# New orders in the fill and at the end of attention, and the experts' sums in four row tiles, in a one-layer tower with soft mixture of experts

### What is the reference?

```python
def reference(x, types, tok_table, pos_table, type_table, gamma, beta,
              Wq, Wk, Wv, Wo, phi, scale, w1, b1, w2, b2):   # x 16x128, D = 192, 12 heads of 16
    h = layernorm(tok_table[x] + pos_table[x] + type_table[types]) * gamma + beta
    a = layernorm(h)
    q, k, v = a @ Wq, a @ Wk, a @ Wv
    h = h + causal_linear_attention(taylor2(q), taylor2(k), v) @ Wo
    xn = l2norm(layernorm(h), axis=2)
    logits = einsum('bmd,dn->bmn', xn, scale * l2norm(phi, axis=0))      # 64 experts
    d, c = softmax(logits, axis=1), softmax(logits, axis=2)
    xs = einsum('bmd,bmn->bnd', xn, d)                                   # one slot per row and expert
    y = gelu(einsum('bnd,ndh->bnh', xs, w1) + b1)                        # w1 64x192x768
    y = einsum('bnh,nhd->bnd', y, w2) + b2                               # w2 64x768x192
    return h + einsum('bnd,bmn->bmd', y, c)
```

### What was edited?

In the fill, the four loads of Wv go from SP's queue to ACT's, and PE does the third couple's position rows, the filler matmuls (two in place of three) and the first transposition ahead of its waits for b1 and for the projection weights. At the couples' end, PE, DVE and ACT take couple 7's norm, transposition and logits ahead of couple 6's dispatch and slots; ACT loads the GELU table after the last slots. w2 of the ninth pair is loaded into a buffer of its own once the last slots are full, and DVE copies it to its place after group 0. The result of w2 is permuted by two matmuls with a 0/1 matrix so that four blocks of 32 rows hold the four blocks of batch rows; the sum is then 16 matmuls of 32 rows of contraction, issued to four row tiles and four PSUM banks in turn, and `wide` has 4 in place of 16 blocks. In the last group, half of the hidden rows are added in PSUM by PE and copied out by ACT, the other half added by DVE, and four stores of two couples each replace eight.

```diff
@@ fill: queues and PE's order
-            for n, w in enumerate((wq, wk, wv)):
-                load_rows(sp, lambda j: w_a[:, j, n * D:(n + 1) * D], lambda q: w_b[q, n * D:(n + 1) * D], w, wqkv_loaded)
+            load_projection(sp, 0, wq)
+            load_projection(sp, 1, wk)
...
             act.preload_act_table_set("natural_log_exp_and_others")
+            act.wait_ge(tok_landed[0][J - 1], 16)
+            load_projection(act, 2, wv)
             first_power(0)
...
+            pe.wait_ge(emb_used, 1)
+            position_rows(2)
+            keep_busy(3, 4 * P, 2)
+            turn_xa(0)
             pe.wait_ge(b1_loaded, 16)
             for t in range(KT2):
                 ins = turn(pe, psum[:, XB + 1, t * NE:(t + 1) * NE], b1_sb[0:NE, t:F:KT2], NE)
             ins.then_inc(b1_turned, 1)
             pe.wait_ge(wqkv_loaded, 16 * 12)
             pe.wait_ge(pad_ready, 1)
-
-            pe.wait_ge(emb_used, 1)
-            position_rows(2)
-            keep_busy(3, 4 * P, 3)
-            turn_xa(0)
@@ couples' end: PE
             weigh(LAST, 0)
+            turn_dispatch(LAST - 2)
             weigh(LAST, 1)
             turn_y(LAST, 0)
             turn_y(LAST, 1)
-            turn_dispatch(LAST - 2)
             slots(LAST - 2)
             turn_yn(LAST)
+            keep_busy(3, 2 * P)
             project_out(LAST)
             turn_xn(LAST - 1)
             logits(LAST - 1)
-            keep_busy(3, 4 * P)
-            turn_dispatch(LAST - 1)
-            slots(LAST - 1)
+            keep_busy(3, 4 * P, 2)
             turn_xn(LAST)
             keep_busy(3, 2 * P)
             logits(LAST)
-            keep_busy(0, 4 * P, 2)
+            turn_dispatch(LAST - 1)
+            slots(LAST - 1)
             turn_dispatch(LAST)
             slots(LAST)
@@ couples' end: DVE
             dispatch_norm(LAST - 2)
+            add_attention(LAST - 1)
...
-            dispatch_max(LAST - 1)
-            dispatch_norm(LAST - 1)
             finish_norms(NC, None, LAST)
             centre_router(LAST)
-            dispatch_max(LAST)
-            dispatch_norm(LAST)
+            for c in (LAST - 1, LAST):
+                dispatch_max(c)
+                dispatch_norm(c)
@@ couples' end: ACT
             copy_xnt(LAST - 1)
+            chain_power(NC)
             stash(LAST - 1)
-            chain_power(NC)
+            copy_xnt(LAST)
             dispatch_exp(LAST - 1)
+            stash(LAST)
             copy_dispatch(LAST - 1)
+            dispatch_exp(LAST)
+            copy_dispatch(LAST)
             copy_slots(LAST - 1)
-            copy_xnt(LAST)
-            stash(LAST)
-            dispatch_exp(LAST)
-
-            act.preload_act_table_set("gelu_and_others")
-            copy_dispatch(LAST)
...
+            act.preload_act_table_set("gelu_and_others")
             act.dma_start(b2_rows, b2).then_inc(b2_loaded, 16)
@@ the ninth pair's w2: SP, DVE
             load_w2(7, 7)
+            sp.wait_ge(xs_full, NC)
+            sp.dma_start(ahead_w2, w2_pairs[SLOTS]).then_inc(ahead_w2_loaded, 16)
...
+                if g == 0:
+                    dve.wait_ge(ahead_w2_loaded, 16)
+                    dve.wait_ge(w2_used, 1)
+                    dve.tensor_copy(w2_slot(0), ahead_w2).then_inc(w2_loaded[0][0], 16)
@@ the sums: PE
+            def permute(g):
+                if g == 0:
+                    pe.wait_ge(perm_ready, 8)
+                pe.wait_ge(y_taken, g + 1)
+                for e in range(2):
+                    ins = mm(psum[:, 4, 0:D], perm[:, e, :], y_in[:, e * D:(e + 1) * D], e == 0, e == 1)
+                ins.then_inc(permuted, 1)
+
+            def rows_under(g, n):
+                pe.wait_ge(added, g * NC)
+                mm(psum[:, sum_bank(g, n), 0:J * D], ident,
+                   hidden[:, J * couple(n):J * (couple(n) + 1), :].rearrange("p j d -> p (j d)"), True, False)
...
-                    for j in range(J):
-                        ins = mm(psum[:, bank, j * D:(j + 1) * D], wide[:, J * c + j, :], y_sb[g % 2], j == 0, True)
-                    ins.then_inc(combined, 1)
+                for half in range(2):
...
                     for j in range(J):
+                        for q in range(4):
+                            n = 4 * half + q
+                            under = g == NG - 1 and at_end(n, True)
+                            r = slice(32 * q, 32 * (q + 1))
+                            ins = mm(psum[:, sum_bank(g, n), j * D:(j + 1) * D], wide[r, J * half + j, :],
+                                     y_sb[g % 2][r, :], j == 0 and not under, True)
+                    ins.then_inc(combined, 4)
@@ the sums: DVE, ACT
-                dve.tensor_tensor(wide, weight_rows[:, g:g + 1, :].to_broadcast([P, B, S]),
-                                  batch_of_row.unsqueeze(2).to_broadcast([P, B, S]), ALU.mult).then_inc(spread_ready, 1)
+                dve.tensor_tensor(wide, weight_rows[:, g:g + 1, :].to_broadcast([P, 4, S]),
+                                  bb_of_row.unsqueeze(2).to_broadcast([P, 4, S]), ALU.mult).then_inc(spread_ready, 1)
...
-                dve.wait_ge(y_low, g + 1)
-                dve.copy_predicated(y_sb[u], odd.to_broadcast([P, D]), psum[:, 4, D:2 * D]).then_inc(y_ready, 1)
...
-                act.copy(y_sb[u], psum[:, 4, 0:D]).then_inc(y_low, 1)
+                act.copy(y_in, psum[:, 4, 0:2 * D]).then_inc(y_taken, 1)
+            keep_y(NG - 1)
+            for n in range(NC):
+                if at_end(n, True):
+                    act.wait_ge(combined, (NG - 1) * NC + 4 * (n // 4 + 1))
+                    act.copy(hidden[:, couple(n) * J:(couple(n) + 1) * J, :],
+                             psum[:, sum_bank(NG - 1, n), 0:J * D].rearrange("p (j d) -> p j d", j=J))\
+                        .then_inc(finished, 1)
@@ the stores: SP
-            for c in range(NC):
-                sp.wait_ge(added, (NG - 1) * NC + c + 1)
-                sp.dma_start(out[J * c:J * (c + 1)].rearrange("b m d -> m b d"),
-                             hidden[:, J * c:J * (c + 1), :]).then_inc(out_stored, 16)
+            for half in range(2):
+                for scalar in (True, False):
+                    c = couple(4 * half + (0 if scalar else 2))
...
+                    sp.dma_start(out[J * c:J * (c + 2)].rearrange("b m d -> m b d"), hidden[:, J * c:J * (c + 2), :])\
+                        .then_inc(out_stored, 16)
```

More of the change, by code:

```diff
@@ L31 @@
 EARLY_SLOT = 6
-LATE = 6520
+LATE = 7560
 TABLES = (8000, 128, 2)
@@ L70, in carve @@
             return views, at
-        (logit, wide, h_sb, h_t, act_t, y_sb0, y_sb1, batch_of_row, b2_rows, expert_rows), end = carve(
-            late, 0, [B * NE, B * S, F, F, F, D, D, B, D, P])
-        moe_end = end
+        (logit, by_expert, wide, y_sb0, y_sb1), end = carve(late, 0, [B * NE, NE * B, 4 * S, D, D])
+        assert end <= W1C + W2C, end
+        (h_sb, h_t, act_t, bb_of_row, perm, b2_rows, expert_rows, max_c, den_c, rec_c), end = carve(
+            late, W1C + W2C, [F, F, F, 4, 2 * P, D, P, B, B, B])
+        assert end <= LATE, end
         logit = logit.rearrange("p (b n) -> p b n", b=B)
-        by_expert = wide[:, 0:NE * B]
-        wide = wide.rearrange("p (b m) -> p b m", b=B)
+        wide = wide.rearrange("p (i m) -> p i m", i=4)
+        perm = perm.rearrange("p (o r) -> p o r", o=2)
         weight_rows = combine_t[:, 1:B:2, :]
@@ L83, in tower_kernel @@
         h_t = h_t.rearrange("p (t e b) -> p t e b", t=KT2, e=G)
+        y_in = act_t[:, 0:2 * D]
         act_t = act_t.rearrange("p (t r) -> p t r", t=KT2)
@@ L86, in tower_kernel @@
         b2_rows = b2_rows[0:NE, :]
-        ahead = late[:, 0:W1C].rearrange("p (k f) -> p k f", k=KT1)
+        ahead_w1 = late[:, 0:W1C].rearrange("p (k f) -> p k f", k=KT1)
+        ahead_w2 = late[:, W1C:W1C + W2C].rearrange("p (e t d) -> p e t d", e=2, t=KT2)
         def w1_slot(k):
@@ L110, in tower_kernel @@
             late, W1C, [J * D, J * D, J * D, 3 * S, J * D, 3 * S, S, S, P, J * P, P, 2 * 2 * DB])
-        (stats, mv, var, rs, tmp, eps, log_v, small, par, den_y, rec_y, max_c, den_c, rec_c, phi_w), end = carve(
-            late, max(end, moe_end), [36, 12, 8, 8, 8, 6, 8, 16, 2, J * H, J * H, B, B, B, 6])
+        (stats, mv, var, rs, tmp, eps, log_v, small, par, den_y, rec_y, phi_w), end = carve(
+            late, end, [36, 12, 8, 8, 8, 6, 8, 16, 2, J * H, J * H, 6])
         assert end <= LATE, end
@@ L160, in tower_kernel @@
         b2_loaded = sem("b2_loaded")
-        ahead_loaded = sem("ahead_loaded")
+        ahead_w1_loaded = sem("ahead_w1_loaded")
+        ahead_w2_loaded = sem("ahead_w2_loaded")
         zeroed = sem("zeroed")
@@ L229, in tower_kernel @@
         act_ready = sem("act_ready")
-        y_low = sem("y_low")
+        y_taken = sem("y_taken")
+        perm_ready = sem("perm_ready")
+        permuted = sem("permuted")
         y_ready = sem("y_ready")
@@ L242, in tower_kernel @@
         added = sem("added")
+        finished = sem("finished")
```

(115 more changed lines are left out.)

3 lines of the change are left out of this document (removed).

### What does the profiler show before the change?

The page is one execution under the profiler, slowest core; times in us unless marked ns, Lnnn a source line. Parts: engine busy times, 40 slices in busy tenths (PEclk is TensorE's granted clock), DMA queues, the critical chain, the costliest instruction groups (busy, mean ns, idle before and its releaser), DMA issues.

```text
span 302.6 us, 6231 instructions
## 1 busy us (share of the span) xinstructions
PE 255.2 (84%) x2529; PEld 178.2 (59%) x2529; DVE 185.2 (61%) x491; ACT 98.4 (33%) x243; POOL 62.3 (21%) x78
## 2 busy tenths in 40 slices
PE   1929698999999999977879957998989891898865
PEld 1926375777778778654434537677565560376435
DVE  6765387887988877664141574686556460294435
ACT  1011546577675766733421450002020200110110
POOL 4753858477333000000100000000000000000000
PEclk9968879999999999989999995999999997799999
DMA  4579175837592000059359999999999999999926
GB/s 80 143 191 343 15 244 147 330 55 312 146 419 92 0 3 3 2 223 422 144 194 415 414 425 413 412 426 411 414 421 417 410 425 414 412 425 404 391 107 210
DMA packets 22141, 82.26 MB, mean 272 GB/s; under 512 B 2624, under 2 KB 8480, under 8 KB 18016
## 3 DMA queue, kind: packets, MB, share of 16 engines
q1 hardware_dynamic: 18704, 78.67, 65.9%
q0 software_dynamic: 2208, 2.56, 4.4%
q10 hardware_dynamic: 1200, 0.64, 0.8%
HBM read 80.09 MB, written 1.77 MB: 271 GB/s over the span
## 4 chain that ended last, share of the span: by engine, by line
DMA 47%; PE 38%; DVE 5%; ACT 5%; SPq 3%; issue 2%; POOL 1%; DVEq 0%; ACTq 0%
DMA ring<-in_L_ffn_w_dram 44%; PE psum L453 33%; PE psum L260 5%; ACT ring L1206 1%; DMA ring<-in_L_attn_Wv_dram 1%; DVE ring L798 1%; SPq L287 1%; DMA late<-in_L_tok_tok_table_dram,late 1%; SPq L288 1%; DMA ring<-in_mask_BS_i_dram 1%; ACT ring L1193 1%; SPq L319 1%; DVE late L803 1%; POOL late L392 1%; DVE ring L1114 0%
## 5 line engine op out<-in xcount | busy, mean ns | idle before, releaser
L453 PE MATMUL psum<-late 128*128 128x192 f32 (+4 forms) x576 | 84.1, 315 | 8.5 <-DVE late L1080 4.0
L453 PEld LDWEIGHTS psum<-late 128*128 128x128 f32 (+2 forms) x576 | 72.4, 190 | 19.3 <-issue 8.8
L453 PE MATMUL psum<-ring 128*32 128x128 f32 (+5 forms) x908 | 63.6, 326 | 7.3 <-ACT ring L1206 2.1
L453 PEld LDWEIGHTS psum<-ring 128*32 128x32 f32 (+3 forms) x908 | 43.6, 149 | 20.5 <-issue 7.5
L453 PE MATMUL psum<-ring,late 128*32 128x384 f32 (+2 forms) x428 | 43.5, 475 | 2.7 <-ACT late L1316 1.8
L1098 DVE TENSOR_TENSOR hidden<-hidden,psum 128x384 f32<-128x384 f32 x64 | 35.4, 553 | 10.6 <-PE psum L453 5.8
L453 PE MATMUL psum<-ring,group_slots 128*32 128x384 f32 x384 | 34.6, 511 | 6.6 <-DMA ring<-in_L_ffn_w_dram 6.6
L798 DVE SCALAR_TENSOR_TENSOR ring<-ring,late 128x512 f32<-128x512 f32 x48 | 31.1, 690 | 10.4 <-ACT ring L1206 9.4
L447 POOL COPY group_slots<-slots_t 64x192 f32<-64x192 f32 (+1 forms) x16 | 5.5, 343 | 134.1 <-PE psum L453 83.6
L453 PEld LDWEIGHTS psum<-ring,late 128*32 128x32 f32 (+1 forms) x428 | 20.5, 122 | 21.1 <-issue 21.1
L1206 ACT ACTIVATE ring<-psum 128x512 f32<-128x512 f32 x48 | 26.1, 595 | 10.5 <-PE psum L453 10.4
(11 more groups left out here) (116 smaller groups left out, 221.3 us busy)
## 6 DMA issues: line engine op xcount, KB each, us to landing
ring<-in_L_ffn_w_dram SPq DMA_DIRECT2D x59, 1152.0 KB, 11.2
ring<-in_L_ffn_w_dram SPq DMA_DIRECT2D x8, 576.0 KB, 6.2
out_dram<-hidden SPq DMA_DIRECT2D x8, 192.0 KB, 2.0
late<-in_L_ffn_w_dram SPq DMA_DIRECT2D x1, 1152.0 KB, 12.6
late<-in_L_tok_tok_table_dram,late POOLq DMA_INDIRECT x16, 3.2
ring<-in_L_tok_type_table_dram SPq DMA_DIRECT2D x1, 192.0 KB, 3.2
pos_type_table<-ring SPq DMA_DIRECT2D x1, 192.0 KB, 1.9
ring<-in_L_attn_Wq_dram SPq DMA_DIRECT2D x2, 96.0 KB
```

The costliest lines, as they stand in the source:

```text
L453: return pe.matmul(to, of, by, start=start, stop=stop, skip_group_check=True)
```

### What were the times without the change?

| what | value |
|---|---|
| time, median of 3 runs | 306.98 us (305.42 to 307.10) |
| the profiled execution's own time | 304.31 us |
| its span in the trace | 302.6 us |
| granted TensorE clock, mean share of full speed | 0.949 |
| busy: PE, PEld, DVE, ACT, POOL | 255.2, 178.2, 185.2, 98.4, 62.3 us |
| moved by DMA | 82.26 MB, mean 272 GB/s |
| the chain that ended last | DMA 47%, PE 38%, DVE 5%, ACT 5% |

### What happened to the run time?

The edit saved 3.0% of the run time.

| | before | after |
|---|---|---|
| time, median | 306.25 us (305.42 to 307.10, 4 runs) | 296.19 us (296.09 to 300.42, 4 runs) |
| ratio of times | | 0.9702, 95% interval 0.9662 to 0.9743 |
| the profiled execution's own time | 304.31 us | 296.20 us |
| its span | 302.6 us | 294.5 us |
| busy: PE, DVE, ACT | 255.2, 185.2, 98.4 us | 241.9, 167.6, 102.8 us |

The kernel is 10.1 us faster by the medians. The ratio weighs all runs, and one of the four of the changed kernel took 300.42 us; by the ratio the gain is 9.1 us (7.9 to 10.4). The profiled execution of before was among its quickest (304.31 us), so the two spans differ by 8.1 us only; a comparison of the traces has to account for those 8.1 us.

A forecast was written before the change was run, and what follows sets the result against it. Fill and couples were taken as a chain of waits ending in PE work, experts as weight-stream-bound, the tail as last sum and stores. Gains of 4, 2.5, 2.8 and 1.5 us took 306.98 to about 296; forecast 297 us, between 292 and 303.

The forecast's parts named there:

- parts of 4, 2.5, 2.8 and 1.5 us: Forecast gains of fill (4), couples' end (2.5), weight stream with one w2 less (2.8) and tail (1.5); sum 10.8 us.
- The fill: Before the first projection: 5.52 us of PE rows and filler can run under the loads; 4 us counted, most carrying.
- the 1.5 us kept back: Fill: of 5.52 us only 4 us counted, as the first transposition still waits for DVE's centring and ACT's copies.
- embedding rows that come late: Fill: some of the gain would be lost to them, so 297 us was taken in place of about 296.
- The couples' end: Before the experts: couple 6's slots (1.25 us) and the table load (1.28 us) leave the chain; 2.5 us gained.
- The ninth pair's w2: Experts' weight stream: one w2 of 1,152 KB less at 418 GB/s, transferred in idle time before group 0; 2.8 us gained.
- The tail: Last group's sum and stores: sum from 5.44 us to under 3 us, against wider copy, permuting matmuls, larger stores; 1.5 us gained.
- The strongest way to the other side: Gathers, low PE clock and DVE's weight copies give the gains back; ends near 308 us; same 0.05, slower 0.04.

### Why was the prediction right in sum and wrong in its parts?

The measured outcome, 10.1 us less, has one main cause: PE no longer does 5.5 us of work that does not need the projection weights behind its wait for them. That order of PE, with one filler of three dropped, put alone into the kernel before, made it 7.1 us faster (ratio 0.9777, 0.9746 to 0.9809); taken out of the changed kernel alone, it cost 7.1 us. The forecast of 297 us, between 292 and 303, held, but its parts of 4, 2.5, 2.8 and 1.5 us did not all: the fill gave about 3 us more than forecast and the tail about 3 us less, and that these two cancelled is luck.

**The fill: right in mechanism, sized too low.** The forecast said that the position rows, the fillers and the first transposition can run under the loads and that 4 us of it would carry through the PE-bound couples. The first projection came at 22.95 us in place of 28.59 us, 5.6 us earlier, and couple 7's scores 6.2 us earlier. The mis-sized term is the 1.5 us kept back because the first transposition still waits for DVE's centring and ACT's copies: it began at 21.52 us, before PE had even started this work in the kernel before (22.03 us), so all of the 5.5 us left the path. The forecast also left out the clock: before, the granted clock was 0.76 from 20 to 40 us; in the changed kernel it was 1.00 from 20 to 30 us and 0.83 from 30 to 40 us. Before, it had fallen to 0.50 at 18 us, while PE stood idle from 15.3 to 18.9 us; in the changed kernel PE works in most of that time, and that this kept the clock up is likely but was not tested. The forecast also set off some loss for embedding rows that come late; none showed, as PE waited for no transfer from 14 to 60 us. The Trainium skill, in "TensorE: Matmul & The Clock Gate", Part 1, says that TensorE's default state is the half clock and that activity releases it. The traces agree: the half clock came behind the idle time just named, and in the changed kernel the position rows of the first two couples, PE's first long work, took 0.85 us for every two matmuls up to 14.8 us, while those of the third couple took 0.49 us from 16.94 us on. The granted clock reads 1.00 over the earlier rows too, which does not fit their durations; so its reading ahead of 15 us is not to be relied on.

**Wv on ACT's queue: no part of it.** The forecast did not count it apart, and rightly: with Wv back on SP's queue the kernel took 296.65 us (ratio 0.9704 against 0.9702), and the first projection started at 22.52 us. What it waits for is the first transposition, which waits for DVE's centring (0.75 us from 20.72 us on).

**The couples' end: 2.5 us forecast; the chain became that much shorter, but the low clock took part of it back.** The forecast took couple 6's slots (1.25 us) and the table load (1.28 us) off the chain. In the trace the table load is gone, but couple 6's slots are still there. From couple 7's first scores to the last slots the changed kernel takes 21.0 us; with the old orders it took 23.4 us with the full clock (the kernel before with PE's fill order alone), and 24.9 us in the kernel before, where couple 7's output projection took 2.93 us with the clock at 0.58 from 135 to 138 us, against 1.56 us now. Then TensorE falls to 0.50 from 138 to 144.5 us: group 0's w1 takes 6.17 us in place of 4.08 us, and 2.9 us of the lead are lost before the weight stream can start. That loss differs from execution to execution: the last piece of 74 PE instructions took 7.3 to 8.8 us in the five traces with the new orders, and 5.9 us in all three with the old, where the clock fell earlier, over steps in which PE waited anyway, or not at all. From couple 7's first scores to the end of group 0's w1 this makes 28.2 to 29.8 us with the new orders and 29.2 to 30.8 us with the old. With the old orders put back the changed kernel took 298.19 us, 2.0 us more (1.4 us by the ratios, and the intervals overlap). So the new orders are worth some 1 to 2 us, less than forecast. What would keep the clock up in this stretch was not tested.

**The ninth pair's w2: right.** 2.8 us were worked out from 1,152 KB at 418 GB/s; without it the kernel took 2.7 us more by the medians (1.8 us by the ratios, with intervals that overlap), and in the traces the second half of the last w2 began 3.1 us later. It pays because its transfer falls into time in which the DMA engines had nothing else to do: from 142.5 to 144.5 us their share is 0.81 with it and 0.00 without it. The experts are bound by the stream (DMA share 1.02 from 160 us on) until 247 us; from there on PE's chain and the stream run side by side to the end.

**The tail: the step that failed.** The forecast said that the sum would fall from 5.44 us to under 3 us, that the adds end with it, and that the tail would be 1.5 us shorter; it priced the end of the sum, and not the first store and the writing behind it. The sum did fall, to 1.58 us, and DVE's and ACT's adds were done 4.9 us after the last w2 matmul in place of 6.9 us. The end did not follow: the span ended 10.6 us after that matmul in place of 9.4 us. All 1.57 MB of the output are written in the tail, at about 300 GB/s before and 320 GB/s now, with the DMA engines full, which takes some 5 us; so the tail is the time to the first store plus that writing. The first store was issued 2.39 us after the last w2 matmul before (295.62 less 293.23) and 3.84 us after it now (287.74 less 283.90), because the wider copy, the permuting matmuls and a second copy come first (the sum starts 1.97 us after that matmul in place of 0.88 us) and a store waits for two couples in place of one. PE's rows under the last sums (1.56 us) also stood between the two halves of the last w2, but cost no time that shows: the last weights landed at 281.6 us and the second half began at 281.76 us. With sums and stores as before and all else new the kernel took 294.75 us, 1.4 us less than the changed one (1.9 us by the ratios). The old sums, slow as they were, gave up one couple each 0.64 us (5.10 us for eight), about as fast as it could be written.

**The strongest way to the other side** had couple 0 waiting for the gathers, the lighter PE at a low clock in experts and tail, and DVE's weight copies holding up the stream. The gathers did not hold couple 0. The clock did fall in the experts (0.83 from 220 to 240 us), at no cost while the stream was the bound. It came close to costing time in the last groups: after 5.69 us of waiting for weights the seventh group's w1 ran from 247.39 us at the low clock, 5.58 us in place of 4.08 us, and PE still reached the second half of the last w2 within 0.2 us of its weights. With PE's old fill order put back into the changed kernel it came 2.5 us behind them. The copy of the ninth pair's w1 now comes after the bias adds, and SP waited 3.2 us for it before it issued a w1 load, yet the stream was 2.1 us shorter.

### What carries over to other kernels?

On an engine that works in order, look at what stands behind each wait and does not need it: here three calls and their wait, moved ahead of a wait for weights, were worth 7.1 us of 306. Before a last stage is made faster, work out what the final stores need at the rate that the trace shows: where they are the floor, only the time to the first store counts, and a quicker sum that delivers its first result later loses.

### What did the runs show of the hardware that was not expected?

TensorE was granted 0.50 for 6.5 us (138 to 144.5 us) behind a stretch in which PE had been busy 3.15 of 4 us, and stayed there for a while although PE was busy without a gap from 138 us on. In the four other traces with these orders the same 74 PE instructions took 7.3 to 7.6 us in place of 8.8 us, so the low stretch there cost less. Sixteen float32 matmuls of 32 rows by 128 columns and 192 moving columns, issued to four row tiles in turn, took 1.58 us; the same sixteen with 128 rows took 5.44 us. Stores from rows of 768 bytes ran at about 300 GB/s in eight issues and about 320 GB/s in four, with the DMA share at 1.00, against 417 GB/s for the weight loads.
